# Layer 0's accumulator added on TensorE through an identity product, and copied back by ScalarE

**Profiler page.** How to read it: one execution, slowest core, us unless ns; L and a number is a source line. 1 busy time by engine, 2 the same in 40 slices (tenths; PEclk the granted TensorE clock), 3 DMA queues, 4 the chain that set the end, 5 groups by cost and what they waited for, 6 DMA issues and landing times.

```text
span 1006.7 us, 22890 instructions
## 1 busy us (share of the span) xinstructions
PE 785.5 (78%) x8696; PEld 667.9 (66%) x8696; DVE 853.5 (85%) x1034; ACT 448.4 (45%) x1008; POOL 306.2 (30%) x224
## 2 busy tenths in 40 slices
PE   0022749999999999999999786897877978779776
PEld 0011447777777777777776576787877978779775
DVE  6190878999999999999995647999999999999895
ACT  5380436566666666666665322322223222232233
POOL 5536000000000000000000312765657656576565
PEclk9996769999999999999999897999999899999898
DMA  8333002122222213131313600313323133232300
GB/s 220 84 111 93 1 27 108 72 124 90 106 105 91 122 73 130 65 130 65 130 65 131 261 1 1 131 72 136 109 94 135 68 135 111 92 134 77 128 4 10
DMA packets 19593, 96.65 MB, mean 96 GB/s; under 512 B 3010, under 2 KB 10924, under 8 KB 13036
## 3 DMA queue, kind: packets, MB, share of 16 engines
q1 hardware_dynamic: 14428, 89.19, 23.1%
q0 software_dynamic: 5136, 7.08, 2.8%
HBM read 52.05 MB, written 44.21 MB: 96 GB/s over the span
## 4 chain that ended last, share of the span: by engine, by line
PE 27%; issue 25%; POOL 22%; DVE 16%; ACT 4%; another core or an unknown queue 2%; DVEq 1%; POOLq 1%; DMA 1%; SPq 0%; ACTq 0%
POOL sm L447 19%; PE bank L1017 8%; PE bank L1007 6%; PE bank L1079 4%; PE bank L1077 4%; DVE kT L751 3%; DVE oh_key L847 3%; DVE oh_lo L842 2%; DVE oh_key L841 2%; PE bank L1111 1%; PE bank L1116 1%; DVE xin L722 1%; POOL res L458 1%; DVE xin L703 1%
## 5 line engine op out<-in xcount | busy, mean ns | idle before, releaser
L447 POOL TENSOR_TENSOR sm<-sm,mbc 128x896 f32<-128x896 f32 (+1 forms) x100 | 211.5, 2146 | 136.5 <-ACT mbc L624 136.5
L1079 PEld LDWEIGHTS bank<-oh_key,oh_lo 128*128 128x128 bf16 x3200 | 170.7, 98 | 48.2 <-issue 47.7
L1077 PE MATMUL bank<-oh_key,oh_lo 128*128 128x100 bf16 x1600 | 183.5, 209 | 15.8 <-DVE oh_key L847 14.2
L1077 PEld LDWEIGHTS bank<-oh_key,oh_lo 128*128 128x128 bf16 x1600 | 156.1, 98 | 52.8 <-ACT gst L577 28.4
L1142 PE MATMUL bank<-qT,kT 128*128 (+1 forms) x1250 | 172.5, 294 | 17.2 <-DVE sm L886 16.2
L1079 PE MATMUL bank<-oh_key,oh_lo 128*128 128x50 bf16 x3200 | 184.1, 188 | 0.0
L1017 PE MATMUL bank<-wsb,hvb 128*128 128x512 f32 (+1 forms) x350 | 168.0, 562 | 19.6 <-DVE kT L751 19.3
L1142 PEld LDWEIGHTS bank<-qT,kT 128*128 128x128 f32 x1250 | 160.9, 207 | 22.3 <-DVE sm L886 16.3
L577 ACT ACTIVATE gst<-bank 128x400 f32<-128x400 f32 x200 | 101.2, 506 | 164.2 <-PE bank L1079 164.2
L1152 PE MATMUL bank<-vals,sm 128*128 128x129 f32 x1250 | 169.2, 290 | 3.1 <-DVE sm L893 2.9
L1152 PEld LDWEIGHTS bank<-vals,sm 128*128 128x128 f32 x1250 | 161.4, 207 | 3.8 <-DVE sm L893 3.8
(11 more groups left out here) (114 smaller groups left out, 682.4 us busy)
## 6 DMA issues: line engine op xcount, KB each, us to landing
gt<-gst SPq DMA_DIRECT2D x25, 1600.0 KB, 5.4
gl_sb<-gt SPq DMA_DIRECT2D x25, 1600.0 KB, 6.6
records<-rec SPq DMA_DIRECT2D x1, 1612.0 KB, 5.2
out<-res SPq DMA_DIRECT2D x24, 64.0 KB, 1.5
chunk<-in_dst_rows,first_i POOLq DMA_INDIRECT x26
win<-records,start_i POOLq DMA_INDIRECT x26
dst_i<-in_dst SPq DMA_DIRECT2D x1, 403.0 KB, 5.7
dstn_i<-in_dst_next SPq DMA_DIRECT2D x1, 403.0 KB, 6.9
```

Source lines behind the costliest of these rows:

```text
L447: pool.tensor_tensor(part, part, mbc[:, v % 2:v % 2 + 1, :].to_broadcast([P, n, P]), ALU.subtract).then_inc(sub_done, 1)
L1077: T.matmul(cells, lo, oh_key[:, u, m, 0:2 * KEYS, i], start=True, stop=False, skip_group_check=True)
L1079: ins = T.matmul(cells[:, KEYS:2 * KEYS], lo, oh_key[:, u, m, (1 + w) * KEYS:(2 + w) * KEYS, i], start=False, stop=w == 2, skip_group_chec ...
```

**Old kernel.**

| | before |
|---|---|
| median of 3 runs | 1008.11 us (1007.42 to 1008.39) |
| profiled execution | 1008.48 us, span 1006.7 us |
| 300 to 360 us: VectorE, TensorE, ScalarE busy | 56.90, 57.44, 38.06 of 60 us |
| the same stretch, TensorE's granted clock | 1.00 |
| 120 to 180 us, TensorE's granted clock | 0.77 |
| ScalarE copies `gst`, `wst`, mean of one | 506 ns, 490 ns |
| VectorE addition into `kT` x175, busy | 107.2 us |

**Reference program.**

```python
def _L0_gnn_ref(x, edge_index, time_diffs, W_S_w, W_S_b, W_N_w, W_N_b):
    row, col = (edge_index[0], edge_index[1])
    self_features = x @ W_S_w.T + W_S_b
    neighbor_features = x[col] @ W_N_w.T + W_N_b
    time_weights = jnp.exp(-time_diffs / TAU)[:, None]
    weighted = neighbor_features * time_weights
    aggregated = jax.ops.segment_sum(weighted, row, num_segments=N_NODES)
    return jax.nn.relu(self_features + aggregated)
...
h = jnp.maximum(_layernorm(x, axis=-1), 0.0)
x = x + _L0_gnn_ref(h, edge_index, edge_weight, ...)
h = jnp.maximum(_layernorm(x, axis=-1), 0.0)
x = x + _L1_gnn_ref(h, edge_index, ...)      # attention over the same edges
return x
```

**Patch.** The addition leaves VectorE. TensorE first multiplies the piece of `kT` by the identity into the PSUM bank (start), then adds the product to it there (stop); ScalarE copies the sum back to `kT`, one piece behind its copy to `wsb`. VectorE keeps only the one-hot tables in the stage, and the statistics of its end.

```diff
+            def act_sum(s, w, j):
+                a, n = PC[j]
+                at = (w + j) % 2
+                act.wait_ge(l0_mm, 2 + NPC * s + j + 1)
+                nc.scalar.copy(kT[:, a * P:(a + n) * P], ps(6 + at)[:, 0:n * P]).then_inc(l0_add, 1)
...
                         if before and j < NPC:
                             act_piece(t - 1, 1 - v, j)
+                        if before and j >= 1:
+                            act_sum(t - 1, 1 - v, j - 1)
...
-            def dve_piece(s, w, j):
-
-                a, n = PC[j]
-                at = (w + j) % 2
-                dve.wait_ge(l0_mm, 2 + NPC * s + j + 1)
-                dve.wait_ge(l0_add, NPC * s + j + 3)
-                cols = slice(a * P, (a + n) * P)
-                V.tensor_tensor(kT[:, cols], kT[:, cols], ps(6 + at)[:, 0:n * P], ALU.add).then_inc(l0_add, 1)
...
-                    if pieces:
-                        dve_piece(*pieces[0])
                     dve.wait_ge(onehot, (t * 2 + u) * HOTS + 1)
                     for w in range(3):
                         V.tensor_tensor(block(1 + w), block(0), along(F_W + w, KEYS), ALU.mult).then_inc(onehot, 1)
-                    for piece in pieces[1:]:
-                        dve_piece(*piece)
...
                 pe.wait_ge(l0_add, NPC + NPC * s + j + 1)
-                T.matmul(ps(6 + at)[:, 0:n], hvb[:, w, :], wsb[:, at, 0:n], start=True, stop=True).then_inc(l0_mm, 1)
+                cols = slice(PC[j][0] * P, PC[j][0] * P + n)
+                T.matmul(ps(6 + at)[:, 0:n], ident[:], kT[:, cols], start=True, stop=False)
+                T.matmul(ps(6 + at)[:, 0:n], hvb[:, w, :], wsb[:, at, 0:n], start=False, stop=True).then_inc(l0_mm, 1)
```

More of the change, by code:

```diff
@@ L543, in act_piece, with act_turn @@
                 nc.scalar.copy(wsb[:, at, 0:n], ps(4 + at)[:, 0:n]).then_inc(l0_ev, 1)
+            def act_sum(s, w, j):
[3 more added lines that the diff above has]
+                nc.scalar.copy(kT[:, a * P:(a + n) * P], ps(6 + at)[:, 0:n * P]).then_inc(l0_add, 1)
+            def act_turn(s, w):
+                act_hv(s, w)
+                for j in range(NPC + 1):
+                    if j < NPC:
+                        act_piece(s, w, j)
+                    if j >= 1:
+                        act_sum(s, w, j - 1)
             with act.If(slow):
@@ L555, in _ @@
                             nc.scalar.copy(f_g[:, 1, a * FH:(a + 1) * FH], ps(2 + a)[:, 0:FH]).then_inc(fs_ev, 1)
[L556 to L559, removed]
                 with act.Fori(0, NT // 2) as i:
@@ L593, in _ @@
                     act_tile(i * 2 + 2, 0, i + 1, True)
-                act_hv(NT - 1, 0)
-                for j in range(NPC):
-                    act_piece(NT - 1, 0, j)
+                act_turn(NT - 1, 0)
             end_stage(act, 2)
@@ L783, in inverse @@
                                        op1=ALU.mult).then_inc(ln_done, 1)
[L785 to L790, removed]
             with dve.If(slow):
@@ L819, in _, with quad @@
                     next_numbers(f_dnum, FD)
[L820 to L824, removed]
+                statistics(0)
             with dve.Else():
-                def quad(t, u, pieces):
+                def quad(t, u):
                     q = t * 2 + u
@@ L847, in quad @@
                         V.tensor_tensor(block(1 + w), block(0), along(F_W + w, KEYS), ALU.mult).then_inc(onehot, 1)
-                    for piece in pieces[1:]:
-                        dve_piece(*piece)
-                def dve_tile(t, v, before, two_before):
-                    quad(t, 0, [(t - 2, v, j) for j in range(3, NPC)] if two_before else [])
-                    quad(t, 1, [(t - 1, 1 - v, j) for j in range(3)] if before else [])
-                dve.wait_ge(s_tab, 2)
[L856 to L864, removed]
+                dve.wait_ge(s_tab, 2)
+                with dve.Fori(0, NT) as t:
+                    for u in range(2):
+                        quad(t, u)
+                statistics(0)
             end_stage(dve, 2)
```

**After the run.** Run time went up by 10.6%.

| | before | after |
|---|---|---|
| median | 1007.39 us (1005.82 to 1008.39, 8 runs) | 1113.98 us (1112.12 to 1116.02, 8 runs) |
| span of the profiled execution | 1006.7 us | 1113.4 us |

The ratio is 1.106, with a 95% interval of 1.1047 to 1.1072: the change makes the kernel 10.6% slower, by 106.6 us.

What follows compares the result with a forecast made beforehand. TensorE was to become the limit at 20.5 us a tile plus 0.1 for joints, against 16.47: 99 us over 24 tiles, 4.5 for the last tile, 3 for the first, about +107 us, so 1115 us, range 1103 to 1127.

Steps and rivals of the forecast that it cites:

- The price of an identity product: Dense stage, TensorE: each full piece's f32 identity product takes 0.86 us, like the product beside it; 5.4 us more a tile.
- The step that TensorE's own work is 15.1 us a tile: Dense stage before the change: a 16.47 us tile, of which TensorE waits 1.4 us for VectorE, leaving about 15.1 us.
- 0.1 us allowed for joints: Dense stage, TensorE: about 0.1 us more a tile, on top of 20.5 us of work.
- the forecast of a tile: Dense stage: TensorE sets 15.1 + 5.4 = 20.5 us, plus joints, against 16.47; 4.1 us for each of 24 tiles.
- The term of 3 us for the first tiles at a lower clock: Start of the dense stage, clock 0.77 in 120 to 180 us: the first tiles cost some 3 us extra.
- The term of 4.5 us for the last tile's layer 0: End of the dense stage: the last tile's layer 0 runs alone, after the groups, and takes about 4.5 us more.
- That ScalarE doesn't bind: Dense stage: ScalarE's evacuations and copies make about 16.5 us a tile, under TensorE's 20.5, and don't hold TensorE.
- The way to the other side: Dense stage: identity products fit TensorE's lost time, only 1.4 us of waits a tile change; near 975 us; chance of faster 0.01.

**Why the prediction was right, and where its terms were off.**

The main cause of the 106.6 us is TensorE's time in the f32 identity products. A full piece's identity product holds TensorE 0.86 us, a tile has 6.25 of them, and TensorE was within 1.1 us a tile (of 16.46 us) of being full before. With the identity products alone taken away and everything else of the change kept, the kernel took 979.86 us, 134 us less, and the tile falls from 20.72 to 15.36 us.

- The predicted time, 1115 us, against 1113.98 us measured: the direction and the engine that limits held. That the total came so near is in part luck, as the terms below show.
- The price of an identity product was read from the product beside it as 0.86 us from start to start, 5.4 us a tile. Measured: 0.86 us, and 5.36 us a tile (20.72 us with them, 15.36 us without).
- The step that TensorE's own work is 15.1 us a tile was off: without the identity products the tile measured 15.36 us, so TensorE had lost 1.1 us a tile before, not 1.4 us. The step had two errors. It counted 14.2 us of waits for one-hot tables as spread over 20 tiles. The same group of rows, cut to 120 to 155 us, holds all of the 14.2 us: TensorE's wait for the first tables of the stage, which the change leaves as it is. The other part, 13.8 us of waits for VectorE's additions, makes 0.7 us a tile, which is less than TensorE lost. Its rows in the kernel before, at the short last piece of two tiles, show what the sum of waits leaves out:

```profile
314.09 0.21 PE L1079 MATMUL bank<-oh_key,oh_lo 128*128 128x50 bf16 x2
315.07 0.49 PE L1017 MATMUL bank<-wsb,hvb 128*128 128x128 f32 x2 [0.76 <-DVE kT L751]
315.71 0.22 PE L1077 MATMUL bank<-oh_key,oh_lo 128*128 128x100 bf16 x1 [0.16 <-issue]
...
330.73 0.21 PE L1079 MATMUL bank<-oh_key,oh_lo 128*128 128x50 bf16 x2
331.70 0.49 PE L1017 MATMUL bank<-wsb,hvb 128*128 128x128 f32 x2 [0.76 <-DVE kT L751]
332.02 0.21 PE L1077 MATMUL bank<-oh_key,oh_lo 128*128 128x100 bf16 x1
```

  A row of one-hot matmuls is followed by the next after 0.05 us, but is recorded as 0.21 us long, and so covers 0.16 us of the wait behind it: TensorE stood still for 0.93 and 0.92 us, where the rows say 0.76 us. In the first of the two tiles the next matmul also comes 0.64 us after the short product, against 0.30 us in the kernel without identity products; what held it there is not shown. In all that is 1.1 us a tile, the mean of the two.
- With 0.1 us allowed for joints, the forecast of a tile came to 20.6 us against 20.72 us, and the 24 tiles to 99 us against 103.3 us. The measured terms give the 103.3 us: 24 tiles with 5.36 us more, less 1.1 us in 23 of them. In the last of the 24 VectorE had no more tables to make, and the product of the short piece didn't wait for it even before.
- The term of 3 us for the first tiles at a lower clock wasn't there. The tile that first carries layer 0 grew from 17.65 to 21.90 us (first copy of `gst` to that of the next tile), by 4.25 us, no more than a later one (16.46 to 20.72 us). The windows of the kernel after show why: the clock is 0.66 only up to 155 us, when the first of that tile's identity products was just starting.

```profile
150.00:155.00 5.00, 4.61 (x58) 4.31 (x59) 5.00 (x5) 2.72 (x7) 0.00 (x0) 0.66 0.81 333
155.00:160.00 5.00, 5.00 (x59) 3.14 (x58) 1.06 (x2) 2.86 (x6) 0.00 (x0) 1.00 0.00 0
```

- The term of 4.5 us for the last tile's layer 0, which runs alone, measured 2.9 us. The identity products cost nearly their whole price there: the stretch from the last copy of `gst` to stage 3 took 11.06 us in the kernel without them and 16.21 us in the kernel after, 5.15 us more. What the prediction left out is that the move of the addition to ScalarE saves time there: the same stretch fell from 13.26 us before to 11.06 us with ScalarE's copies and no identity products, by 2.2 us. Before, TensorE stood idle in it behind VectorE, which had its statistics to make between two additions:

```profile
555.88 1.32 PE L1017 MATMUL bank<-wsb,hvb 128*128 128x512 f32 x4 [1.75 <-DVE kT L751]
```

- These misses, 4.3 us too little in the 24 tiles and about 4.6 us too much in the first tiles and the last, cancelled by luck. The total is nearer to the measurement than its terms are.
- That ScalarE doesn't bind held. In the kernel after it waits for TensorE ahead of its copies of the sums, 133.1 us in all. With the identity products added and VectorE copying the sums back, so that ScalarE had no work more than before, the kernel took 1113.12 us, the same time. Its work had been put at 16.5 us a tile, but the terms given for it (16 copies of 0.5 us, 14 of 0.56 us) add up to 15.8 us; it was busy for 202.35 of 300 us, 14.0 us a tile.
- The way to the other side, in which the identity products cost nothing and the time is near 975 us, has its measure: the kernel without them took 979.86 us. It needed idle time in TensorE that isn't there; with every identity product made twice the tile grew by the same 5.37 us once more.

By the Trainium skill, page "FP8 and Floating Point Precision", section "TensorE Precision Notes", a true FP32 product takes four passes through the array. The runs agree nearly: 512 columns against the identity took 0.86 us in f32 and 0.22 to 0.23 us in bf16, a factor of 3.8. With the identity product in bf16 the kernel took 1014.86 us and its tile 16.71 us.

**What to carry to other kernels.**

Moving an addition into PSUM by an identity product isn't free for TensorE: in f32 it costs as much as the product that it goes with, 0.86 us for 512 columns here. Before moving work from the fullest engine, work out the tile of the engine that receives it, from start to start and not from busy times; here that was 15.4 us against 16.5 us, so only 1.1 us could be won and 5.4 us was added. And a wait summed over a long window has to be cut into shorter ones before it is divided by the number of tiles: 14.2 of the 28 us read here were paid once, at the start. The safest measure of a wait was the tile itself, with it and without it: 16.46 and 15.36 us.

**What the runs showed of the hardware that was not expected.**

- VectorE's copy of a 512-column piece from PSUM to SBUF is no shorter than its addition of that piece to SBUF: 688 and 683 ns on average. The Trainium skill, page "VectorE: DVE Perf Modes", section "Why PSUM operands drop a tier", says that an f32 operation with an operand in PSUM runs at VectorE's single rate; both forms have one, and the two means agree with it.
- A bf16 matmul that reads every other 16-bit element of the f32 accumulator, 512 of them, held TensorE for 0.22 to 0.23 us. By an estimate from the one-hot products (200 columns in 0.10 us, so 0.26 us) the stride cost nothing that shows; no run read the columns without it.
- ScalarE could be busy for 273.51 of 300 us, in the kernel without identity products, and still not show up in TensorE's pace.
- An f32 product of 512 columns stands in the profile as two records with starts 0.43 us apart (329.36 and 329.79 us in the kernel after); the 0.86 us are both.
